# Reordering vector-engine evictions and output transposes inside one batch of a 16-head attention

## Chip, cores and metric

The kernel runs on one core of a Trainium2 chip. The metric is the device time of one execution in microseconds (us). Names of engines: PE is TensorE, DVE is VectorE, ACT is ScalarE, POOL is GpSimd, SP is SyncE.

## The reference

Four blocks follow one another on x (16 batches, 128 positions, 128 features): a first cross attention with box relations, a nested attention, a second cross attention with a relative bias, and a mixture of experts. The change lies in the first one only. Cut to what matters:

```
g   = relu(einsum('bnmd,hd->bhnm', emb(boxes), Wg) + bg)        # 16 heads, 128 x 128 each
q,k,v = (layernorm(x) @ Wq.T + bq), (ctx @ Wk.T + bk), (ctx @ Wv.T + bv)   # 16 heads of 64
a   = einsum('bhqd,bhkd->bhqk', q, k) / sqrt(64)
mn  = softmax(log(clip(g, 1e-6)) + a, axis=-1)
out = einsum('bhqk,bhkd->bqhd', mn, v).reshape(b, nq, 1024)
x   = x + tanh(g_xattn[0]) * (out @ Wo.T + bo)
```

All of it is float32.

## The kernel before

Everything stays on the chip. The first attention walks over 16 batches; each batch has four groups g = 0..3 of four heads. Each engine runs a `body(b, par, known, it)` of its own with the four groups written out by hand, and the engines meet only through semaphores, which count jobs. Batches 2 to 9 run in a loop of two bodies, the others are unrolled (`known` is the batch number there). The work is software pipelined: body b computes the scores of batch b, projects q, k and v of batch b+1, finishes the output of batches b-1 and b-2, and prepares the box relations of batches b+2 to b+5.

The jobs that matter, with the line at which the profile shows them:

- On PE: `job_g` (relation weights of b+1, matmuls of 512 columns into banks D and T), `job_t` (four transposes of the probabilities, L1909), `job_qk` and `job_v` (projections of b+1, into A and D), `job_pv` (probabilities times values into bank O, two groups behind), `job_ot(n, half)` (four transposes of half of the finished output `Os` into the bank bY1, shown as T, L1934), `job_y` (output projection, 16 matmul instructions into the same bank), `job_s(b, half)` (scores of two groups into S0 and S1), and `job_h` (transpose of the normalized x, L1864). Apart from L1909, L1934 and L1864 all are shown at the helper's line L1859.
- On DVE: `top` (negated maximum of the scores, L1780), the product of relation weights and exponentials into `Pe` (L1805), `evict_v` (L1729), `evict_k` (L1735), `evict_o` (a reciprocal L1745 and a product L1747, from bank O into `Os`), `evict_ot` (copy of the transposed output, L1752), `evict_y` (gate and residual into X, L1756 and L1758), and the reduction of angles: `turns`, `whole` (L1661), `turns_off` part 0 (L1666) and part 1 (L1669).
- On ACT: the exponentials of a group (four instructions, L1584), the copy of the transposed probabilities `PT` (L1590), `evict_g` (L1563), `evict_qk` (L1554), and in g = 2 `sines` with a table load ahead of the sine and one ahead of the next exponential (L1546 to L1548).
- On POOL: `relations` (two instructions of 512 elements, L1497 and L1501), which waits for `turns_off` part 0.
- On SP: 16 transfers per batch that spread the relation weights (L1431), started by `evict_g`.

The order within a body is written by hand, and an engine executes its own list strictly in that order. The waits around the change:

```
job_ot(n, 0): Oe of group 1 of n, ye of n-1        job_ot(n, 1): Oe of group 3 of n, evict_ot(n, 0)
job_pv(b, g): PT of g, evict_o of the group before
job_s(b+1, 0): evict_k of b+1, exponentials of (b, 3)
relations(b+5): turns_off part 0 of b+3
```

`job_ot`, `job_y` and half of `job_g` share one bank, so `job_ot(n, 1)` can't begin before `evict_ot(n, 0)` has emptied it.

Of the kernel before, what the change touches and what calls it, by code (L numbers as in the profile page):

```python
# [37 lines left out]
LAST = B - 1  # L38
# [86 lines left out]
def build_program(nc, A, out, stop=99):  # L125
    ctx = ExitStack()
    with ctx:
# [98 lines left out]
        for st in (NEST, REL):  # L226
            n = st.name
# [38 lines left out]
        def tile(i):  # L266
            return KR[:, i // 8, 128 * (i % 8):128 * (i % 8) + 128]
# [19 lines left out]
        first, behind, w0, w1, w_slot = (tile(5)[:, 16 * i:16 * i + 16] for i in range(5))  # L287
# [26 lines left out]
        def vjob(b, i):  # L314
            return 2 + i if isinstance(b, int) and b < 0 else b * 5 + (6 + i)


        def xrow(n):
            return X[:, bass.ds(n, 1), :].rearrange("p a d -> p (a d)")
# [1297 lines left out]
        def _(dve):  # L1617
# [32 lines left out]
            def bound(n, par):  # L1650
                dve.wait_ge(s_absb, n + 1)
                V_.tensor_scalar(F[par], F[par], kind[:, 4:5], None, ALU.max).then_inc(s_abs, 1)
# [10 lines left out]
            def turns_off(n, par, part):  # L1663
                if part == 0:
                    dve.wait_ge(s_t2, n + 1)
                    V_.scalar_tensor_tensor(R[par], Kb, -TURN_HI, F[par], ALU.mult, ALU.add).then_inc(s_c2, 1)  # L1666
                else:
                    dve.wait_ge(s_c2, n + 1)
                    V_.scalar_tensor_tensor(R[par], Kb, -TURN_LO, R[par], ALU.mult, ALU.add).then_inc(s_redc, 1)  # L1669
# [68 lines left out]
            def evict_o(b, g):  # L1738

                while g < 0:  # L1740
                    g += 4
                    b = b - 1
                OA = bO[:, 0:4 * (DK + 1)].rearrange("p (j c) -> p j c", j=4)
                dve.wait_ge(s_Of, b * 4 + (g + 1))
                V_.reciprocal(rs[:, g, :], OA[:, :, DK]).then_inc(s_rs, 1)  # L1745
                dve.wait_ge(s_rs, b * 4 + (g + 1))
                V_.tensor_tensor(Os[:, 4 * g:4 * g + 4, :], OA[:, :, 0:DK],  # L1747
                                 rs[:, g, :].unsqueeze(2).to_broadcast([128, 4, DK]), ALU.mult).then_inc(s_Oe, 1)

            def evict_ot(n, half):  # L1750
                dve.wait_ge(s_ot, n * 2 + (half + 1))
                V_.tensor_copy(OTs[:, 4 * half:4 * half + 4, :].rearrange("p t q -> p (t q)"), bY1[:, :]).then_inc(s_ote, 1)  # L1752

            def evict_y(n):
                dve.wait_ge(s_y, n + 1)
                V_.scalar_tensor_tensor(xrow(n), bY1[:, 0:128], gates[:, 0:1], xrow(n), ALU.mult, ALU.add).then_inc(s_ye, 1)  # L1756
                dve.wait_ge(s_ye, n + 1)
                V_.tensor_tensor(xrow(n), xrow(n), bob[:], ALU.add).then_inc(s_x1, 1)  # L1758
# [26 lines left out]
            def body(b, par, known, it):  # L1785
                for g in range(4):
                    u = b * 4 + g
                    first = known == 0
                    more = known is None or known < LAST
                    if g == 3 and not first:  # L1790
                        evict_ot(b - 1, 0)
                    if g == 2 and known not in (0, 1):
                        evict_y(b - 2)
                    if g % 2 == 0:
                        top(b, g + 1)
                    if not (first and g < 3):
                        evict_o(b, g - 3)
                    if g == 1 and (known is None or known + 3 <= LAST):
                        prep(b + 3, 1 - par)
                    if g == 0 and (known is None or known + 2 <= LAST):  # L1800
                        norm(b + 2, par)
                    dve.wait_ge(s_exp, u + 1)
                    if g % 2 == 0:
                        dve.wait_ge(s_gd[g // 2], (b + 1) * GD)
                    V_.scalar_tensor_tensor(Pe[g % 2][:], G[par][:, 4 * g:4 * g + 4, :], GMIN, Pe[g % 2][:], ALU.max,  # L1805
                                            ALU.mult).then_inc(s_P, 1)
                    if g == 3 and not first:
                        evict_ot(b - 1, 1)
                    if more:
                        evict_v(1 - par, g, vjob(b, g))  # L1810
                        evict_k(b + 1, 1 - par, g)
                    two, three, four = (known is None or known + n <= LAST for n in (2, 3, 4))
                    if g == 0 and two:
                        clamp(b + 2, par)
                    if g == 0 and four:
                        magnitude(b + 4, par)
                    if g == 1 and four:
                        bound(b + 4, par)
                    if g == 1 and three:
                        turns(b + 3, 1 - par)  # L1820
                    if g == 3 and three:
                        turns_off(b + 3, 1 - par, 1)
                    if g % 2 == 1 and (more or g < 3):
                        top(b + (g + 1) // 4, (g + 1) % 4)
                    if g == 2 and three:
                        whole(b + 3)
                        turns_off(b + 3, 1 - par, 0)
                    if known is not None and known >= B - 2:
                        start_nest(4 * (known - (B - 2)) + g)
                if known is None or known + 2 <= LAST:  # L1830
                    evict_h(par, vjob(b, 4))
# [23 lines left out]
        def _(pe):  # L1855
# [17 lines left out]
            def job_qk(n, par, g, hjob, half):  # L1873
                if g == 0:
                    pe.wait_ge(s_Ve, hjob + 1)
                    pe.wait_ge(s_ctx[par], (half + 1) * 16)
                wait(pe, s_ke, n * 4 + g)
                for i in range(2):
                    t = 2 * g + i
                    mm(bA[:, 128 * i:128 * i + 128], WqT[:, 128 * t:128 * t + 128], hTs[par][:])  # L1880
                for i in range(2):
                    t = 2 * g + i
                    last = mm(bA[:, 256 + 128 * i:384 + 128 * i], WkT[:, 128 * t:128 * t + 128], ctxS[par][:])
                last.then_inc(s_qk, 1)
# [41 lines left out]
            def job_ot(n, half):  # L1926
                pe.wait_ge(s_Oe, n * 4 + (2 * half + 2))
                if half == 0:
                    wait(pe, s_ye, n)
                else:  # L1930
                    pe.wait_ge(s_ote, n * 2 + 1)
                for i in range(4):
                    t = 4 * half + i
                    last = nc.tensor.transpose(bY1[:, 128 * i:128 * i + 128],  # L1934
                                               Os[:, 2 * t:2 * t + 2, :].rearrange("p h d -> p (h d)"), ident[:])
                last.then_inc(s_ot, 1)
# [30 lines left out]
            def body(b, par, known, it):  # L1967
                first = known == 0
                more = known is None or known < LAST
                for g in range(4):  # L1970
                    if g < 2 and more:
                        job_g(b + 1, 1 - par, g)
                    if g == 3 and not first:
                        job_ot(b - 1, 1)
                    if not (first and g == 0):
                        job_t(b, g - 1)
                    if more:

                        job_qk(b + 1, 1 - par, g, 1 if first else vjob(b - 1, 4), it + par)
                    if more:  # L1980
                        job_v(b + 1, 1 - par, g, vjob(b, g), it + par)
                    if not (first and g < 2):
                        job_pv(b, g - 2, par)
                    if g == 1 and more:
                        pe.wait_ge(s_Ge, b * 4 + 8)
                    if g == 1 and known not in (0, 1):
                        job_y(b - 2)
                    if g == 2 and not first:
                        job_ot(b - 1, 0)
                    if g == 1:  # L1990
                        job_s(b, 1, par)
                    elif g == 3 and more:
                        job_s(b + 1, 0, 1 - par)
                    if known is not None and known >= B - 2:
                        start_nest(4 * (known - (B - 2)) + g)
                if known is None or known + 2 <= LAST:
                    job_h(b + 2, par, vjob(b, 4))
# [116 lines left out]
```

## Time and profile before

| | us |
|---|---|
| median of 3 runs | 845.05 (844.13 to 846.25) |
| profiled execution, its own time | 845.96 |
| span of the profiled execution | 844.0 |
| PE busy | 700.6 (83%) |
| DVE busy | 518.2 (61%) |
| ACT busy | 466.6 (55%) |
| POOL busy | 219.9 (26%) |

The first attention takes about the stretch from 56 to 450 us. A busy PE is not PE at its peak: matmuls are pipelined, and the granted clock (the column PEclk) may be half of the full one. So the stretch is best read batch by batch, with the clock beside it.

### The profile page before, as it was taken

The page shows a single profiled execution, that of the slowest core. Times are in us where ns is not written, and L with a number is a line of the kernel's source. Part 1 is how long each engine was busy: PE and PEld are TensorE (multiplying, and loading weights), DVE is VectorE, ACT ScalarE, POOL GpSimd, SP SyncE. Part 2 cuts the span into 40 slices and gives each one's busy share as a digit, 9 for nine tenths or more (in the row PEclk, how much of TensorE's full clock was granted, in tenths as well). Part 3 has the DMA queues.
Part 4 walks back from the last instruction along what each step waited for, and adds up shares of the span by engine and source line. Part 5 has one row for each costly group of instructions (what it writes and reads, how often), then busy time and mean ns, then how long its engine had stood idle before and what let it go on. Part 6 is the DMA issues. An engine that isn't in the chain of part 4 may idle for free.

```text
span 844.0 us, 15451 instructions
## 1 busy us (share of the span) xinstructions
PE 700.6 (83%) x4652; PEld 555.6 (66%) x4652; DVE 518.2 (61%) x1608; ACT 466.6 (55%) x1349; POOL 219.9 (26%) x324
## 2 busy tenths in 40 slices
PE   0556989899999999999778999999999999983760
PEld 0244677777777777777665677677778777882550
DVE  4543567776666766665654777856786776853210
ACT  3145567776666655766434778757765565740220
POOL 2311011110111101000132556322233434424244
PEclk9987799999999999999989999989997797975895
DMA  7212122222222222222203600000000000001322
GB/s 265 76 36 44 38 54 49 48 53 53 53 53 41 42 44 43 45 54 50 51 1 137 178 0 0 1 8 8 8 7 17 17 17 12 7 4 50 62 22 19
DMA packets 57121, 37.29 MB, mean 44 GB/s; under 512 B 6981, under 2 KB 54510, under 8 KB 56432
## 3 DMA queue, kind: packets, MB, share of 16 engines
q1 hardware_dynamic: 53744, 34.55, 17.1%
q0 software_dynamic: 3328, 2.13, 1.8%
q8 instruction: 25, 0.41, 0.2%
q14 instruction: 24, 0.20, 0.1%
HBM read 15.63 MB, written 5.32 MB: 25 GB/s over the span
## 4 chain that ended last, share of the span: by engine, by line
PE 61%; DVE 13%; issue 7%; ACT 6%; DMA 5%; SPq 5%; POOL 2%; DVEq 0%; ACTq 0%; POOLq 0%
PE D L1859 10%; PE A L1859 6%; PE O L1859 5%; PE O L1005 4%; PE S L631 4%; PE T L1859 4%; PE S L1859 4%; PE T L1909 3%; PE O L631 3%; PE S L1005 3%; SPq L1431 3%; DMA out_dram<-pad 3%; PE T L1934 2%; DVE nmx L1780 2%; PE T L1048 2%
## 5 line engine op out<-in xcount | busy, mean ns | idle before, releaser
L1584 ACT ACTIVATE Pe<-S,nmx 128x128 f32<-128x128 f32 x256 | 73.4, 377 | 90.9 <-DVE nmx L1780 90.7
L834 ACT ACTIVATE kZ<-kZ,nmx 128x128 f32<-128x128 f32 x256 | 81.8, 394 | 59.9 <-DVE nmx L908 59.9
L1859 PEld LDWEIGHTS O<-Vs,PT 128*128 128x128 f32 x512 | 67.0, 195 | 24.3 <-ACT PT L1590 12.2
L1859 PE MATMUL D<-pad,Wblk 32*128 32x512 f32 x128 | 70.7, 675 | 12.4 <-ACT Gc L1563 11.7
L1859 PE MATMUL O<-Vs,PT 128*128 128x65 f32 x512 | 67.1, 275 | 13.9 <-ACT PT L1590 6.2
L1005 PEld LDWEIGHTS O<-pad,PT 128*128 128x128 f32 x512 | 68.8, 209 | 7.2 <-issue 5.9
L1005 PE MATMUL O<-pad,PT 128*128 128x9 f32 x512 | 68.5, 261 | 4.9 <-DVE valM L917 4.5
L1859 PE MATMUL T<-pad,Wblk 32*128 32x512 f32 x128 | 70.7, 675 | 0.0
L1780 DVE TENSOR_REDUCE nmx<-S 128x4 f32<-128x512 f32 x64 | 43.6, 686 | 36.6 <-PE S L1859 36.6
L1805 DVE SCALAR_TENSOR_TENSOR Pe<-G,Pe 128x512 f32<-128x512 f32 x64 | 43.8, 684 | 34.0 <-ACT Pe L1584 30.6
L1590 ACT COPY PT<-T 128x512 f32<-128x512 f32 x63 | 37.4, 593 | 45.0 <-PE T L1909 45.0
L778 POOL TENSOR_TENSOR pad<-rowM,hm_rel 128x512 f32<-128x512 f32 x32 | 32.6, 1039 | 112.8 <-ACT rowM L812 112.8
L1506 POOL TENSOR_TENSOR rstd<-mv,epst 128x1 f32<-128x1 f32 x16 | 7.7, 479 | 174.7 <-DVE mv L1714 174.7
L1497 POOL TENSOR_TENSOR pad<-valM,valN 128x512 f32<-128x512 f32 (+1 forms) x16 | 17.6, 1098 | 127.4 <-DVE pad L1666 116.7
L1729 DVE TENSOR_TENSOR Vs<-D,bvb 128x256 f32<-128x256 f32 x64 | 27.0, 421 | 38.7 <-PE D L1859 38.7
L1859 PE MATMUL A<-hTs,WqT 128*128 128x128 f32 x256 | 46.9, 314 | 4.1 <-DVE kZ L1735 4.0
L1735 DVE TENSOR_TENSOR kZ<-A,bk 128x256 f32<-128x256 f32 x64 | 26.9, 420 | 37.2 <-ACT qS L1554 37.2
L1909 PEld LDWEIGHTS T<-ident,Pe 128*128 128x128 f32 x256 | 32.6, 158 | 25.8 <-issue 22.0
L1554 ACT ACTIVATE qS<-A,bq 128x128 f32<-128x128 f32 x128 | 41.0, 384 | 13.5 <-PE A L1859 13.5
L429 ACT ACTIVATE kZ<-S,nmx 128x128 f32<-128x128 f32 x128 | 45.7, 389 | 3.2 <-DVE nmx L569 3.2
L1909 PE MATMUL T<-ident,Pe 128*128 128x128 f32 x256 | 47.0, 313 | 0.2 <-DVE Pe L1805 0.2
L901 DVE TENSOR_TENSOR kZ<-S,pad 128x512 f32<-128x512 f32 x64 | 41.0, 682 | 9.2 <-PE S L1005 8.6
(239 smaller groups left out, 1817.7 us busy)
## 6 DMA issues: line engine op xcount, KB each, us to landing
G<-Gc SPq DMA_DIRECT2D x256, 64.0 KB
ctxS<-ctxT_dram SPq DMA_DIRECT2D x32, 64.0 KB, 2.2
slot_rows<-blank SPq DMA_DIRECT2D x1, 1048.0 KB, 7.7
pad<-slot_rows SPq DMA_DIRECT2D x8, 131.0 KB, 2.8
pad<-rel_bias_dram SPq DMA_DIRECT2D x1, 1024.0 KB, 4.9
pad<-mask_dram SPq DMA_DIRECT2D x1, 1024.0 KB, 7.0
G<-W_e_dram SPq DMA_DIRECT2D x1, 1024.0 KB, 9.0
G<-V_e_dram SPq DMA_DIRECT2D x1, 1024.0 KB, 12.5
```

The lines of the kernel that those rows point to most:

```text
L429: last = nc.scalar.activation(P4[at][:, j, :], bS[g % 2][:, 128 * j:128 * j + 128], ACT.Exp, bias=nmx[:, g % 2, j:j + 1], accum_out=sums[: ...
L631: return nc.tensor.matmul(o, l, r, start=start, stop=stop)
L834: last = nc.scalar.activation(P4[g][:, j, :], P4[g][:, j, :], ACT.Exp, bias=nmx[:, g % 2, j:j + 1])
L901: V_.tensor_tensor(P4[g][:], bS[g % 2][:, :].rearrange("p (j k) -> p j k", j=4), bias1[:, 4 * g:4 * g + 4, :], ALU.add).then_inc(st.s_add, 1)
L1005: return nc.tensor.matmul(o, l, r, start=start, stop=stop)
L1554: last = nc.scalar.activation(qS[par][:, t, :], bA[:, 128 * i:128 * i + 128], ACT.Identity, bias=bq[:, t:t + 1], scale=DK ** -0.5)
L1584: last = nc.scalar.activation(Pe[g % 2][:, j, :], bS[g % 2][:, 128 * j:128 * j + 128], ACT.Exp, bias=nmx[:, g % 2, j:j + 1])
L1590: nc.scalar.copy(PT[(g - 1) % 2][:].rearrange("p j q -> p (j q)"), bP[:, :]).then_inc(s_Te, 1)
L1780: V_.tensor_reduce(nmx[:, g % 2, :], bS[g % 2][:, :].rearrange("p (j k) -> p j k", j=4), AX.X, ALU.max, negate=True).then_inc(s_mx, 1)
L1805: V_.scalar_tensor_tensor(Pe[g % 2][:], G[par][:, 4 * g:4 * g + 4, :], GMIN, Pe[g % 2][:], ALU.max, ALU.mult).then_inc(s_P, 1)
L1859: return M(o, l, r, start=start, stop=stop)
L1909: last = nc.tensor.transpose(bP[:, 128 * j:128 * j + 128], Pe[g % 2][:, j, :], ident[:])
```

## The change

On DVE, `evict_o(b, -1)` (last group of the batch before) and `evict_y(b - 2)` move from g = 2 to the end of g = 1, ahead of `top(b, 2)`. `evict_ot(b-1, 0)` moves from the start of g = 3 to g = 2, behind `evict_k`. In g = 3 `evict_ot(b-1, 1)` moves ahead of the product into `Pe`, behind `evict_o(b, 0)`, and `turns_off` part 0 moves from the end of g = 2 to behind it. On PE, `job_ot(b-1, 1)` moves from the start of g = 3 to behind `job_t` and `job_qk` of that group. No instruction is added or taken away, and no wait is changed.

```diff
@@ vector engine, body
-                    if g == 3 and not first:
-                        evict_ot(b - 1, 0)
-                    if g == 2 and known not in (0, 1):
-                        evict_y(b - 2)
+                    two, three, four = (known is None or known + n <= LAST for n in (2, 3, 4))
                     if g % 2 == 0:
                         top(b, g + 1)
-                    if not (first and g < 3):
+                    if g == 3 or not (first or g == 2):
                         evict_o(b, g - 3)
+                    if g == 3 and not first:
+                        evict_ot(b - 1, 1)
+                    if g == 3 and three:
+                        turns_off(b + 3, 1 - par, 0)
...
                     V_.scalar_tensor_tensor(Pe[g % 2][:], G[par][:, 4 * g:4 * g + 4, :], GMIN, Pe[g % 2][:], ALU.max,
                                             ALU.mult).then_inc(s_P, 1)
-                    if g == 3 and not first:
-                        evict_ot(b - 1, 1)
                     if more:
                         evict_v(1 - par, g, vjob(b, g))
                         evict_k(b + 1, 1 - par, g)
-                    two, three, four = (known is None or known + n <= LAST for n in (2, 3, 4))
+                    if g == 2 and not first:
+                        evict_ot(b - 1, 0)
...
                     if g == 3 and three:
                         turns_off(b + 3, 1 - par, 1)
+                    if g == 1 and not first:
+                        evict_o(b, -1)
+                    if g == 1 and known not in (0, 1):
+                        evict_y(b - 2)
                     if g % 2 == 1 and (more or g < 3):
                         top(b + (g + 1) // 4, (g + 1) % 4)
                     if g == 2 and three:
                         whole(b + 3)
-                        turns_off(b + 3, 1 - par, 0)
@@ tensor engine, body
-                    if g == 3 and not first:
-                        job_ot(b - 1, 1)
                     if not (first and g == 0):
                         job_t(b, g - 1)
                     if more:
                         job_qk(b + 1, 1 - par, g, 1 if first else vjob(b - 1, 4), it + par)
+                    if g == 3 and not first:
+                        job_ot(b - 1, 1)
                     if more:
                         job_v(b + 1, 1 - par, g, vjob(b, g), it + par)
```

## Rows read from the trace of the kernel before

**Rows 1.** Waits of PE from 100 to 440 us: us, times, longest.

```profile
PE T L1934 <- DVE OTs L1752: 19.1, 15, 1.7
...
PE O L1859 <- DVE Os L1747: 5.6, 5, 2.5
```

**Rows 2.** Busy time batch by batch, then granted clock, DMA share, GB/s.

```profile
112.99:135.97 22.98, 20.57 (x163) 16.50 (x163) 15.98 (x43) 15.41 (x37) 3.17 (x4) 1.00 0.28 55
...
158.29:181.19 22.90, 20.77 (x163) 16.77 (x165) 15.98 (x43) 15.32 (x37) 3.17 (x4) 1.00 0.25 49
181.19:204.65 23.46, 21.45 (x161) 17.81 (x157) 16.16 (x43) 15.41 (x37) 3.17 (x4) 0.93 0.26 52
204.65:228.59 23.94, 21.96 (x162) 18.10 (x161) 16.16 (x41) 15.41 (x37) 3.17 (x4) 0.93 0.24 48
...
371.99:395.44 23.45, 21.93 (x162) 18.05 (x162) 13.12 (x32) 14.86 (x36) 0.00 (x0) 0.93 0.24 49
395.44:419.82 24.38, 21.77 (x162) 17.95 (x163) 14.82 (x44) 11.37 (x33) 2.70 (x8) 0.93 0.24 45
```

**Rows 3.** PE in time order, one batch: start, us, idle time before it.

```profile
204.72 0.69 PE L1859 MATMUL D<-pad,Wblk 32*128 32x512 f32 x1
...
215.90 1.16 PE L1859 MATMUL S<-kZ,qS 64*128 64x128 f32 x16
...
218.37 0.60 PE L1859 MATMUL D<-WvT,ctxS 128*128 128x256 f32 x2
219.75 1.10 PE L1859 MATMUL O<-Vs,PT 128*128 128x65 f32 x8 [0.78 <-DVE Os L1747]
...
222.49 1.11 PE L1934 MATMUL T<-ident,Os 128*128 128x128 f32 x4 [1.20 <-DVE OTs L1752]
...
225.95 0.60 PE L1859 MATMUL D<-WvT,ctxS 128*128 128x256 f32 x2
...
227.31 1.16 PE L1859 MATMUL S<-kZ,qS 64*128 64x128 f32 x16
...
228.67 0.69 PE L1859 MATMUL D<-pad,Wblk 32*128 32x512 f32 x1
```

**Rows 4.** PE in time order, an earlier batch at full clock.

```profile
128.26 1.10 PE L1859 MATMUL O<-Vs,PT 128*128 128x65 f32 x8 [0.78 <-DVE Os L1747]
...
131.00 0.66 PE L1934 MATMUL T<-ident,Os 128*128 128x128 f32 x4 [1.20 <-DVE OTs L1752]
...
132.82 0.60 PE L1859 MATMUL D<-WvT,ctxS 128*128 128x256 f32 x2
...
134.19 1.16 PE L1859 MATMUL S<-kZ,qS 64*128 64x128 f32 x16
```

**Rows 5.** Two stretches of rows 3, columns as in rows 2.

```profile
218.85:222.50 3.65, 1.67 (x14) 1.32 (x13) 3.58 (x10) 3.62 (x7) 0.39 (x1) 1.00 0.40 87
222.50:225.85 3.35, 3.35 (x16) 3.35 (x17) 1.31 (x4) 2.91 (x7) 1.69 (x2) 0.50 0.41 75
```

**Rows 6.** DVE in time order, the batch of rows 3.

```profile
217.09 0.69 DVE L1780 TENSOR_REDUCE nmx<-S 128x4 f32<-128x512 f32 x1 [1.64 <-PE S L1859]
...
219.43 0.68 DVE L1805 SCALAR_TENSOR_TENSOR Pe<-G,Pe 128x512 f32<-128x512 f32 x1
```

**Rows 7.** ACT in time order, the batch of rows 3.

```profile
217.81 1.14 ACT L1584 ACTIVATE Pe<-S,nmx 128x128 f32<-128x128 f32 x4 [3.55 <-DVE nmx L1780]
...
219.97 1.28 ACT L1546 ACT_TABLE_LOAD   x1
...
223.82 1.14 ACT L1584 ACTIVATE Pe<-S,nmx 128x128 f32<-128x128 f32 x4
```

**Rows 8.** DVE and POOL in time order, in the nested attention.

```profile
503.42 0.17 DVE L533 TENSOR_TENSOR rs<-rs,wide 128x4 f32<-128x4 f32 x1
...
506.09 1.04 POOL L350 TENSOR_TENSOR Gc<-valM,hm_nest 128x512 f32<-128x512 f32 x1
...
506.76 0.39 DVE L533 TENSOR_TENSOR rs<-rs,wide 128x4 f32<-128x4 f32 x1
```

## The prediction

> **What bounds the kernel now.** I read the page first for busy times. PE leads with 83% of the span, so the question in the first attention is what PE waits for. The list of PE's waits answers it: the longest is the second half of the output transposes, which waits for DVE's copy of the first half, 15 times and 19.1 us in all; the product with the values waits for DVE's `Os` too, 5.6 us [rows 1]. Then I cut the stretch at each first maximum of a batch. Batches 2 to 4 take 68.20 us together, from 112.99 to 181.19, at full granted clock (2.4 GHz), which is 22.7 each; batch 5 takes 23.46, and batches 6 to 12 take 23.9 each with a mean clock of 0.93 (371.99 less 204.65 is 167.34, by 7 is 23.91) [rows 2]. So the same order costs over a microsecond more once the clock dips in each batch.
>
> The order of one batch in time shows where. PE ends its projection at about 218.81 (the next group begins 0.44 behind such a start), and stands until DVE has evicted `Os`, at 219.75: 0.94 us. It does eight matmuls and four transposes, stands again for 1.20 us, and from 222.49 on runs slowly until 225.95 [rows 3]. The granted clock in this slow stretch is 0.50 (1.2 GHz), and just before it PE was busy 1.67 of 3.65 us [rows 5]. The same jobs took 131.00 to 132.82 = 1.82 us at full clock [rows 4], here 3.46, so the dip costs 1.64 us. A batch is therefore 20.13 us of PE work at full clock, 0.94 and 1.20 of standing, and 1.64 of slow clock, together 23.91.
>
> **What the change moves, part by part.** No duration changes; only what stands ahead of what.
>
> The eviction of the last `Os` group and `evict_y` go ahead of `top(b, 2)`. DVE is idle there: it waits 1.64 us for the scores, until 217.09 [rows 6]. The moved work is about 0.6 us for `evict_o` and about 0.7 for `evict_y`, whose `job_y` precedes the scores on PE and is done as the scores begin, 215.90. So `evict_y` runs from about 216.0 to 216.7, and `top(b, 2)` still starts at 217.09: cost nothing, with 0.4 us of cover left. If `evict_y` came later than that, each 0.1 us beyond the cover would delay every later step of the batch by 0.1. In return `top(b, 3)` follows at once, 0.6 us earlier, the product into `Pe` starts when the exponentials end (217.81 + 1.14 = 218.95, instead of 219.43 [rows 6, 7]), and `job_pv(b, 0)` finds its bank free: the 0.94 us go.
>
> Now the transposes. PE does `job_pv` from 218.81, `job_ot(b-1, 0)` from 219.74, then `job_t(b, 2)` at 220.2 (its `Pe` is ready at 219.7, its bank is emptied by ACT at 219.4), `job_qk` at 220.7 (`evict_k` ends at 220.4), and only at 221.6 `job_ot(b-1, 1)`. DVE has copied the first half from 220.4 to 221.1, so the 1.20 us go too. The work from there to the next scores is 134.19 - 128.26 - 1.20 = 4.73 us at full clock [rows 4], in whichever order it stands, and puts PE at those scores at 218.81 + 4.73 = 223.5, where before it came at 227.31.
>
> What is late next: those scores overwrite the banks from which ACT takes the exponentials of group 3, and ACT has its own list: exponentials of group 2, copy, `evict_qk`, a table load of 1.28 us, two sines, a second table load, and the exponentials of group 3, which end at 223.82 + 1.14 = 224.96 [rows 7]. Nothing of that list starts earlier after the change, since `top(b, 2)` does not. So `job_s(b+1, 0)` starts at about 225.03, and PE stands 1.5 us there. The new period goes round by ACT: from scores to scores 225.03 - 215.90 = 9.13, from there to `job_g` 228.67 - 227.31 = 1.36, and from `job_g` to the second scores 215.90 - 204.72 = 11.18 [rows 3], in all 21.67 us. Of the 3.78 us that PE lost, 1.54 stay as the new wait; 2.24 are gained per batch.
>
> DVE in group 3 does `evict_o(b, 0)`, `evict_ot(b-1, 1)` at about 222.2 and `turns_off` part 0 from 222.8 to 223.5 while it would otherwise wait for the exponentials. Behind the product (225.0) it evicts v, k, does part 1, and reaches `top(b+1, 0)` at 226.9, 0.7 us after its scores. The next exponentials then end at 228.8, 0.4 us before ACT could copy the next transposes anyway, so this is hidden.
>
> `turns_off` part 0 triggers POOL's `relations`, two instructions of 1.04 us. They move from 222.1-224.3 to about 223.8-226.0 and now overlap the product of two SBUF tensors at 225.0. In the nested attention such an overlap shows: a DVE product of 128x4 takes 0.17 us alone and 0.39 beside a POOL instruction that ends at 507.13, and it ends 0.02 after it [rows 8]. So DVE is held until POOL is done: at most 1.0 us for the product, of which 0.6 is hidden as said (0.4 on ACT, 0.2 on PE's bank), 0.4 us on the path. From nothing (the product gets there first, by hundredths) to 0.4 in the nine batches 2 to 10 that still have relations, 0 to 3.6 us; I take 2, as the start times are too close to call. The Trainium skill, SBUF — State Buffer, section "SBUF: two separate sides", says that the port pair is an exclusive lock, also against a DVE instruction with two SBUF inputs. By that rule alone, which the row agrees with, the full 3.6 us would be lost and the time would be near 824.
>
> SP's 16 transfers start by `evict_g`, which keeps its place behind `job_g`; they land at about 228.9, and the next `evict_g` comes at 229.6 rather than 231.8, so 0.7 us of cover remain. If that were gone, the delay would count one for one.
>
> **The sum.** Batches 6 to 12: 7 x 2.24 = 15.7. Batches 2 to 4: 68.20 less 3 x 21.67 = 3.2. Batches 5 and 13: 23.46 and 23.45 [rows 2], 1.8 each. Batch 14 has no sines, so PE bounds it: 24.38 [rows 2] less the wait and the dip of the other batches, 1.20 + 1.64, gains 2.8. Batches 1 and 15: 1 together, an estimate: one wait of the longest kind of rows 1, 1.7, and part of it lost again. Together 26.3. Off go 2 for POOL, and 1.5 for three turns of the loop, where PE's queue lags by half a microsecond once it no longer trails in slow clock. 845.96 - 22.8 = 823.2 for a profiled execution; the median of the runs lies 0.9 lower, so 822.
>
> **Rivals.** *The clock still falls* (2 in 10). The one gap of 1.5 us is longer than either old one, and it stands between light jobs. Against: batches 2 to 4 had the same two gaps as later ones and stayed at 1.00 [rows 2, 4], and PE's standing falls from 1.98 in 3.65 us [rows 5] to 1.5. If it falls in half of 13 batches, 6.5 x 1.64 = 10.7 come back: 833; in all of them 843, which with a chance of 1 in 20 more is no measurable change (a measurement of this kernel can tell 0.3%, 2.5 us). The Trainium skill, TensorE: Matmul & The Clock Gate, section "HAM oscillation — how this bites in real kernels", describes a kernel that pays the slow clock anew at each tile because it waits once per tile; by that reading the last case is the one to expect, and the full-clock batches with the same gaps speak against it.
>
> *Slower: the clock stays low twice as long* (3 in 100). If the gap brings 7 us of half clock per batch, 3.5 us of work are lost, 1.2 more than is gained, and 13 batches give about 861. The turning point is 2.24 / 0.5 = 4.5 us of low clock per batch; here it is 3.35 [rows 5].
>
> *More than forecast* (6 in 100): no lag, no POOL loss and a faster end of the stage: 813 to 817.
>
> **Chances.** Forecast, 817 to 828: 0.66. Clock falls in part, 828 to 842: 0.20. All of it comes back: 0.05. Slower: 0.03. Better still: 0.06. The range 815 to 834 leaves out the tail of the clock rival, the two bad cases and part of the best one. Faster by over 0.3% is then 0.92, same 0.05, slower 0.03.
>
> **What would show it.** The wait of L1934 for `OTs` gone; a new wait of `job_s` (PE S) for ACT's `Pe` of about 1.5 us per batch in batches 2 to 13; periods of 21.7 us, up to 22.1 where the product into `Pe` is stretched beside POOL; clock 1.00 in the batches; `top(b, 2)` 0.1 us behind its scores. Wrong would be: periods near 23 with clock 0.93 (the rival), `top(b, 2)` late (cover of `evict_y` gone), ACT waiting for a DMA before `evict_g`.

## The result, and the profile after

The change makes the kernel slower: 872.88 us in the median of 4 runs (870.13 to 879.97) against 845.65 for the kernel before (4 runs), a ratio of 1.0322 with a 95% interval of 1.0281 to 1.0364. The forecast was 822. One kernel's executions can differ by over 1.5%; a ratio is formed only from those within 1.5% of the kernel's fastest, and where just one is left, none is given below. The profiled execution took 879.97 us, its span is 877.9.

First the waits of PE from 100 to 440 us, after (us in total, times, longest), to be read against [rows 1]:

```profile
PE S L1862 <- ACT Pe L1584: 23.0, 13, 1.8
PE D L1867 <- DVE Vs L1729: 3.4, 7, 0.6
PE D L1862 <- issue: 1.5, 3, 0.6
```

The change did to the waits what it says. The 19.1 us behind DVE's `OTs` and the 5.6 behind `Os` are gone, and the scores now wait for ACT's exponentials, 13 times, 1.8 us each. A second wait is new too: L1867 is the transpose of x in `job_h`, and it stands behind the eviction of v. Then the stretches, columns as in [rows 2]: two batches after, then batches 2 to 14 and the rest of the program.

```profile
244.14:270.86 26.72, 24.12 (x161) 19.04 (x159) 16.84 (x42) 15.32 (x37) 3.17 (x4) 0.82 0.21 41
270.86:298.15 27.29, 24.84 (x163) 19.84 (x165) 16.90 (x42) 15.32 (x37) 3.17 (x4) 0.81 0.21 43
112.79:450.65 337.86, 311.66 (x2093) 247.71 (x2092) 211.90 (x526) 194.28 (x475) 34.22 (x48) 0.83 0.22 43
450.65:877.90 427.25, 360.02 (x2224) 283.00 (x2224) 258.94 (x948) 223.46 (x774) 166.25 (x248) 0.86 0.11 29
```

The same two of the kernel before:

```profile
112.99:419.82 306.83, 279.53 (x2093) 229.47 (x2092) 204.48 (x526) 195.04 (x475) 33.44 (x48) 0.94 0.25 48
419.82:844.00 424.18, 357.35 (x2224) 281.93 (x2224) 258.03 (x948) 223.71 (x774) 166.21 (x249) 0.86 0.11 29
```

The 13 batches took 306.8 us and now take 337.9. That is 31.0 of the 33.9 us by which the span grew; what follows them gives 3.1, and what precedes them is 0.2 shorter. A batch lasts 23.9 us before and about 26.0 after, and the granted clock over the batches fell from 0.94 to 0.83. The order of one batch after, PE alone (start, us, idle time before it), against [rows 3]:

```profile
265.62 1.00 PE L1862 MATMUL O<-Vs,PT 128*128 128x65 f32 x8
268.39 1.16 PE L1862 MATMUL S<-kZ,qS 64*128 64x128 f32 x16 [1.77 <-ACT Pe L1584]
270.07 0.48 PE L1867 MATMUL D<-ident,hS 128*128 128x128 f32 x1 [0.51 <-DVE Vs L1729]
270.97 1.21 PE L1862 MATMUL D<-pad,Wblk 32*128 32x512 f32 x1 [0.43 <-issue]
...
274.68 1.11 PE L1912 MATMUL T<-ident,Pe 128*128 128x128 f32 x4
...
286.41 1.16 PE L1862 MATMUL S<-kZ,qS 64*128 64x128 f32 x16
```

And two stretches of it, columns as in [rows 2]:

```profile
265.40:269.80 4.40, 2.38 (x26) 2.05 (x24) 2.79 (x4) 4.34 (x10) 2.08 (x2) 0.99 0.39 75
269.85:280.05 10.20, 9.55 (x33) 6.44 (x35) 5.51 (x15) 4.44 (x13) 0.00 (x0) 0.51 0.11 25
```

PE reaches the scores at 266.6 and stands until 268.39, then twice more, 0.51 and 0.43 us. From 269.85 on it has 1.2 GHz for 10.2 us, [rows 5] showed 3.35. All of `job_g`, the transposes and two projections run slowly: from `job_g` to the next scores it takes 286.41 - 270.97 = 15.44 us, where before it took 11.18 [rows 3]. These 4.26 us are more than the 2.24 that the order was to give.

The other batches look alike. Behind each of the 13 waits for ACT the clock record of the profile has a stretch at 1.2 GHz: seven of 10.2 us and six of 6.8, 113 us together. The kernel before had ten of 3.4 us, 34 together. If all the work in them were bound by PE, half of the difference, some 39 us, would be lost to the clock; against the 31 us found, the order itself would have saved about 8, or 0.6 per batch. That is an estimate, and it is what remains of the forecast's 2.24 without the dip of 1.64.

DVE and POOL in the same batch show the collision that the prediction put at 0.4 us:

```profile
268.28 1.40 DVE L1806 SCALAR_TENSOR_TENSOR Pe<-G,Pe 128x512 f32<-128x512 f32 x1 [1.60 <-ACT Pe L1584]
269.60 0.41 DVE L1729 TENSOR_TENSOR Vs<-D,bvb 128x256 f32<-128x256 f32 x1
```

```profile
268.09 1.04 POOL L1501 TENSOR_TENSOR pad<-pad,scl 128x512 f32<-128x512 f32 x1 [0.17 <-POOL pad L1497]
```

The product takes 1.40 us instead of 0.68 [rows 6]: it is held until POOL ends at 269.13 and needs 0.55 more. The eviction of v follows it in DVE's list, and `job_h`, which uses the same bank, waits for that. The Trainium skill, SBUF — State Buffer, section "SBUF: two separate sides", calls this a lock held for the whole instruction; by that rule, the trace agrees.

### The profile page after: what moved, and what is told of

It is laid out like the page before. It is cut to its first block, busy times and chain, and to the rows that moved or that the text cites. A ratio compares the mean times of both kernels' runs of the same rounds, so it can differ in the third digit from the quotient of the medians.

```text
span 877.9 us, 15451 instructions
## 1 busy us (share of the span) xinstructions
PE 735.4 (84%) x4652; PEld 575.2 (66%) x4652; DVE 527.0 (60%) x1608; ACT 465.6 (53%) x1349; POOL 220.7 (25%) x324
## 4 chain that ended last, share of the span: by engine, by line
PE 59%; ACT 14%; DVE 9%; issue 7%; DMA 4%; SPq 3%; POOL 2%; DVEq 0%; ACTq 0%; POOLq 0%
PE D L1862 12%; PE A L1862 5%; PE O L1005 4%; PE O L1862 4%; PE S L1862 4%; PE S L631 4%; PE T L1862 4%; PE S L1005 3%; PE O L631 3%; PE T L1912 3%; DMA out_dram<-pad 3%; ACT Pe L1584 2%; ACT L1548 2%; ACT L1546 2%; PE T L1048 2%
## 5 line engine op out<-in xcount | busy, mean ns | idle before, releaser
L1862 PE MATMUL D<-pad,Wblk 32*128 32x512 f32 x128 | 93.5, 866 | 12.9 <-ACT Gc L1563 11.3
L1862 PE MATMUL T<-pad,Wblk 32*128 32x512 f32 x128 | 93.5, 866 | 0.0
L1862 PEld LDWEIGHTS O<-Vs,PT 128*128 128x128 f32 x512 | 74.7, 211 | 10.3 <-ACT PT L1590 3.7
L1005 PEld LDWEIGHTS O<-pad,PT 128*128 128x128 f32 x512 | 71.9, 217 | 7.7 <-issue 6.5
L1862 PE MATMUL O<-Vs,PT 128*128 128x65 f32 x512 | 71.4, 287 | 3.6 <-DVE Os L1747 3.6
L1806 DVE SCALAR_TENSOR_TENSOR Pe<-G,Pe 128x512 f32<-128x512 f32 x64 | 51.1, 799 | 36.9 <-ACT Pe L1584 33.3
L1862 PE MATMUL S<-kZ,qS 64*128 64x128 f32 x512 | 41.7, 307 | 25.2 <-ACT Pe L1584 25.2
L1862 PEld LDWEIGHTS D<-pad,Wblk 32*128 32x128 f32 x128 | 29.5, 254 | 43.0 <-issue 29.4
L1862 PEld LDWEIGHTS S<-kZ,qS 64*128 64x128 f32 x512 | 35.2, 206 | 29.6 <-issue 27.4
L1862 PEld LDWEIGHTS A<-hTs,WqT 128*128 128x128 f32 x256 | 41.9, 232 | 9.7 <-DVE kZ L1735 5.7
```

The lines of the kernel that those rows point to most:

```text
L1005: return nc.tensor.matmul(o, l, r, start=start, stop=stop)
L1862: return M(o, l, r, start=start, stop=stop)
```

## Experiments

Theory 1: each step of the reordering works, and the loss is the slow clock behind the one gap. Theory 2: the new waits themselves (ACT, v, the stretched product) cost the time and the clock is a bystander. The totals below are of batches 2 to 14, each from the one profiled execution of its kernel; times of the whole are medians of all runs, ratios with their interval are against the kernel before on the same chip.

| kernel | batches 2 to 14, us | clock | whole, us | ratio |
|---|---|---|---|---|
| before | 306.8 | 0.94 | 845.65 | |
| the change | 337.9 | 0.83 | 872.88 | 1.032 (1.028 to 1.036) |
| fill_full | 289.7 | 1.00 | 836.07 | |
| fill_light | 297.9 | 0.97 | 845.6 | |
| fill_3 | 297.1 | 0.97 | 829.25 | 0.981 (0.977 to 0.986) |
| fill_toff_back | 287.7 | 1.00 | 823.41 | 0.976 (0.970 to 0.981) |
| toff_back | 334.8 | 0.83 | 879.75 | |
| only_o_y | 300.3 | 0.96 | 845.37 | 0.995 (0.990 to 1.001) |
| only_ot | 298.4 | 0.96 | 846.53 | 0.999 (0.994 to 1.004) |
| g_after_qk | 369.4 | 0.79 | 917.86 | 1.086 (1.081 to 1.092) |
| sines_g1 | 281.5 | 0.97 | 818.57 | 0.968 (0.964 to 0.971) |
| before_sines_g1 | 308.0 | 0.94 | 847.94 | 0.999 (0.995 to 1.003) |
| g_in_gap | 281.5 | 0.99 | 817.84 | 0.967 (0.964 to 0.970) |
| sines_v_toff | 280.2 | 0.99 | 813.81 | 0.959 (0.953 to 0.965) |
| g_gap_v_toff | 276.8 | 1.00 | 815.0 | 0.961 (0.957 to 0.964) |
| g_gap_sines | 276.0 | 0.99 | 818.29 | 0.966 (0.961 to 0.970) |
| all_moves | 277.5 | 1.00 | 823.4 | 0.969 (0.965 to 0.973) |

The two columns of times need not agree: outside these batches the profiled executions took from 530 us (fill_full) to 556 (only_o_y), against 537.2 in the kernel before. In that of all_moves it was 551.5, which is why its batches are among the shortest and its whole is not.

**PE kept at work in the gap.**

```diff
                     elif g == 3 and more:
+                        for _ in range(7):
+                            mm(bO[:, 384:512], ident[:], ident[:])
                         job_s(b + 1, 0, 1 - par)
```

> The changed kernel with seven extra products of the identity with itself (128 rows, 128 columns, some 1.5 us at full clock) written into unused columns of bank O just ahead of the first scores of the next batch, so that PE works while it would wait for ACT. The output is the reference's. Theory 1 (the reordering did what it says, and the slow granted clock that follows the one long gap costs 4.4 us per batch): the clock stays at or near 1.00 through the batches, periods fall from 26.2 to about 22 us, the time to 815-830 us. Theory 2 (the new waits themselves cost the time: scores behind ACT 1.8 us, the transpose of x behind the late eviction of v 0.5 us, the stretched product): nothing of that is touched, so 865-880 us.

Measured: 821.34 us in the profiled execution, 835.5 to 838.9 in the others, which is beyond the 815 to 830 expected but far from 865; no trace shows where these lose their 14 to 18 us. Two batches with relations and one without, and PE's waits:

```profile
221.71:244.04 22.33, 21.32 (x177) 18.01 (x175) 16.94 (x42) 15.34 (x37) 3.17 (x4) 1.00 0.26 51
244.04:266.84 22.80, 22.07 (x178) 18.37 (x180) 17.00 (x42) 15.34 (x37) 3.17 (x4) 1.00 0.24 49
311.35:333.11 21.76, 21.60 (x177) 18.18 (x175) 16.30 (x43) 15.34 (x37) 1.09 (x2) 1.00 0.26 51
```

```profile
PE D L1867 <- DVE Vs L1729: 4.8, 9, 0.6
PE O L1862 <- DVE Os L1747: 4.1, 4, 2.5
PE S L1862 <- ACT Pe L1584: 1.9, 12, 0.2
```

Useless work makes the kernel faster. ACT, v and the product are as late as before the filler, and the 13 batches fall from 337.9 to 289.7 us with the clock at 1.00 in all of them. Theory 2 falls: in this execution 48 us of the stage hang on the clock. The period without relations, 21.76, is the forecast one, 21.67.

The filler with three of its seven products, and all seven with 32 rows:

```diff
-                        for _ in range(7):
+                        for _ in range(3):
```

> The changed kernel with three of the seven filler products: about 1.1 of the 1.8 us of the gap stay, and the half microsecond behind the scores too, so in sum what the kernel before had, with the late work of the change. If only the length of the gap decides: clock mostly 1.00 and 820-835 us; if the sum of the standing decides: the clock falls in about half of the batches, 840-860 us.

```diff
-                            mm(bO[:, 384:512], ident[:], ident[:])
+                            mm(bO[:, 384:512], ident[0:32, :], ident[0:32, :])
```

> The same filler with only 32 of the 128 rows of the array, same columns, same count. The output is the reference's. If being busy in the gap is all that matters to the clock: 815-830 us as with the full filler. If it matters what PE does there: the clock falls as before, 865-880 us. Theory 2 expects 865-880 us here too, so it is judged together with the full filler.

Measured: 829.25 and 845.6 us. With three products a gap of 1.1 us stays in each of the 13 batches, and the clock falls in three of them; with the light filler there is no gap ahead of the scores, and it falls in three as well. One batch that keeps the clock and one that loses it, of the kernel with three products, and then of the one with the light filler:

```profile
230.21:252.54 22.33, 20.43 (x169) 17.12 (x165) 16.94 (x42) 15.34 (x37) 3.17 (x4) 0.99 0.25 50
252.54:278.46 25.92, 24.30 (x170) 19.30 (x172) 16.90 (x42) 15.34 (x37) 3.17 (x4) 0.88 0.22 43
```

```profile
199.65:225.75 26.10, 25.51 (x178) 20.35 (x180) 16.90 (x42) 15.31 (x37) 3.17 (x4) 0.87 0.22 43
225.75:248.08 22.33, 21.45 (x177) 18.09 (x175) 16.95 (x42) 15.31 (x37) 3.17 (x4) 1.00 0.26 50
```

With the full filler the same two batches take 22.80 and 22.81 us, so a dip costs 3.1 and 3.3 us here. A shorter stop, or light work in it, makes most of the dips vanish, but not all. More than that these two traces don't say, as each shows one execution. For the light filler my expectation of either all or nothing was wrong.

**Each half of the change alone.** The kernel before with only `evict_o(b, -1)` and `evict_y` moved, and the kernel before with only the transposes, their evictions and `turns_off` moved. The first diff is against the kernel before (the same lines leave their old place in group 2), the second against the changed kernel:

```diff
+                    if g == 1 and not first:
+                        evict_o(b, -1)
+                    if g == 1 and known not in (0, 1):
+                        evict_y(b - 2)
                     if g % 2 == 1 and (more or g < 3):
                         top(b + (g + 1) // 4, (g + 1) % 4)
```

> The kernel before with one half of the change: the last eviction into Os and the residual go ahead of the third maximum; the output transposes and their evictions stay where they were. Theory 1: the wait of 0.8 to 0.9 us per batch goes, the wait of the second transposes for their bank (1.2 us) stays, some 0.3 us of waiting for ACT follows, and whether it wins hangs on the clock: 825 us if it stays up, 845-855 us if the remaining gap brings it down. Theory 2: 1 us per batch is gained, about 832 us.

```diff
+                    if g == 2 and known not in (0, 1):
+                        evict_y(b - 2)
...
-                    if g == 3 or not (first or g == 2):
+                    if not (first and g < 3):
                         evict_o(b, g - 3)
...
-                    if g == 1 and not first:
-                        evict_o(b, -1)
-                    if g == 1 and known not in (0, 1):
-                        evict_y(b - 2)
```

> The kernel before with the other half: the output transposes, their evictions and the first part of the angle remainder moved, the eviction into Os and the residual left behind the third maximum. PE then has two short gaps (0.9 us for Os, some 0.6 us for ACT) instead of one long one, while the late product, the late eviction of v and the wait of the transpose of x are as in the changed kernel. Theory 1: clock mostly up, about 822-830 us. Theory 2: the new waits are all there but for 1 us, about 865 us.

Measured: 845.37 and 846.53 us, neither to be told from the kernel before. Either half shortens the 13 batches of its profiled execution (300.3 and 298.4 us instead of 306.8), and both together lengthen them to 337.9. The effects don't add. The second half alone leaves two shorter stops, 0.64 and 0.94 us; where the clock holds and where it falls:

```profile
227.48:249.43 21.95, 19.66 (x161) 16.11 (x158) 16.58 (x42) 15.34 (x37) 3.41 (x4) 1.00 0.26 51
249.43:275.55 26.12, 24.20 (x165) 18.84 (x167) 16.71 (x42) 15.35 (x37) 3.41 (x4) 0.87 0.22 45
```

Where the clock holds, its batches with relations take 21.95 and 22.86 us in turns, near the forecast; where it falls, in four of the 13, up to 3.3 us more are paid. My 822 to 830 us missed: the whole did not follow.

The first half alone is the more telling one, for it leaves a single stop that is as long as the one of the whole change. It stands elsewhere, ahead of the second transposes; the stop, and the whole of the low stretch that follows it:

```profile
219.69 0.66 PE L1936 MATMUL T<-ident,Os 128*128 128x128 f32 x4 [1.88 <-DVE OTs L1752]
```

```profile
220.99:224.40 3.41, 3.41 (x17) 3.23 (x15) 1.85 (x4) 3.04 (x9) 0.55 (x1) 0.50 0.40 79
```

Twelve of the 13 batches have such a stop, of 1.9 to 2.1 us. The clock falls in seven, and each time for 3.4 us only. So the length of the stop does not explain the loss of the change; its place, or what PE does behind it, has to.

**The collision with POOL, at full clock and at low clock.**

```diff
-                    if g == 3 and three:
-                        turns_off(b + 3, 1 - par, 0)
...
                         whole(b + 3)
+                        turns_off(b + 3, 1 - par, 0)
```

> The changed kernel with the full filler, and the first part of the angle remainder put back to the end of group 2, so that POOL's two relation instructions no longer run beside the product of group 3. At full clock this measures what that collision costs: with the filler alone the periods with relations are 22.3 and 22.8 us and those without 21.75. If the collision is the difference: 21.7 to 22.0 us in all batches, some 6 us less than the filler alone. If loop turns or the transfers are the difference: no change. The other rival of the prediction, 0.4 us per batch: 22.1 to 22.4 us.

> The changed kernel with the first part of the angle remainder back at the end of group 2 and nothing else: the product of group 3 is no longer held by POOL, so the transpose of x does not wait 0.5 us behind the scores, while the gap of 1.8 us ahead of them stays. If the gap alone brings the clock down and the 32-row matmuls behind it are what it has to climb back through: still 7 to 10 us of low clock per batch, 862-875 us. If the second wait is needed for the long low stretch: low stretches of 3.4 us or none, 825-848 us.

With the filler: 823.41 us, and batches 3 to 12 all take 22.0 to 22.1, with relations and without:

```profile
217.85:239.88 22.03, 21.76 (x177) 18.07 (x177) 16.30 (x43) 15.32 (x37) 3.17 (x4) 1.00 0.26 49
305.96:327.99 22.03, 21.76 (x177) 18.07 (x177) 16.29 (x43) 15.31 (x37) 1.09 (x2) 1.00 0.26 51
```

The collision costs (22.33 + 22.80) / 2 - 22.03 = 0.54 us per batch over this order, and 0.8 over the batches of the same kernel that have no relations (21.76). I had 0.4 as its most. The 13 batches gain only 2.1 us by it, not the 6 that I expected, since those without relations take 0.27 longer in this order and the last one 0.96. Without the filler: 859.1 to 887.7 us, 334.8 for the 13 batches, where I expected 862 to 875 for the whole. The wait of `job_h` for v is gone from that trace, and the stop ahead of the scores is down from 1.77 to 1.26 us, but for the last one, with another of 0.27 us shortly before:

```profile
242.11 2.01 PE L1861 MATMUL S<-kZ,qS 64*128 64x128 f32 x16 [1.26 <-ACT Pe L1584]
```

The clock falls all the same behind 12 of the 13 stops, twice for 17.1 us, and those two batches take 29.84. So the gap ahead of the scores is enough without the wait behind it, and it need not be 1.77 us long.

**What stands behind the gap.** The relation matmuls moved behind the projection of q and k in group 0:

```diff
-                    if g < 2 and more:
+                    if g == 1 and more:
                         job_g(b + 1, 1 - par, g)
...
                         job_qk(b + 1, 1 - par, g, 1 if first else vjob(b - 1, 4), it + par)
+                        if g == 0:
+                            job_g(b + 1, 1 - par, 0)
```

> The changed kernel with the gap left as it is, but the first half of the relation matmuls behind the projection of q and k in group 0, so that after the gap come transposes and projections of 128 rows. It asks why the clock stays low 7 to 10 us per batch and not 3.4 as before the change. If the light relation matmuls behind the gap hold it down: low stretches of 3.4 to 7 us, periods 23.5 to 25, 840-858 us. If only the gap with the half-microsecond wait behind it counts: no change, 868-880 us.

Measured: 917.86 us, the worst of all, and the reverse of what I expected. One batch takes 30.7 us. A stretch of it, columns as before:

```profile
281.30:295.30 14.00, 13.98 (x43) 8.39 (x44) 5.08 (x16) 4.78 (x15) 1.09 (x2) 0.50 0.00 0
```

PE is recorded busy in 13.98 of 14.00 us, and the granted clock stays at 1.2 GHz throughout. In that stretch stand the projections of q and k, the relation matmuls of both halves (32 rows), between them the projection of v and the product with the values (65 columns), then four transposes and the next projection. The stops are nearly the same (1.77, 0.51 and 0.25 us in this batch); what follows them is not. The stretch as a whole lasts 17.1 us, and eight batches have one of that length.

**Real work in place of the gap.** Two moves remove the gap by the order alone. The sines with their table loads go to group 1 on ACT, which has idle time there:

```diff
-                    if g == 2 and (known is None or known + 2 <= LAST):
+                    if g == 1 and (known is None or known + 2 <= LAST):
                         sines(b + 2, par)
```

> The changed kernel with one move on ACT: the sines with their two table loads go from group 2 to the end of group 1, where ACT waits 3.5 us for the third maximum. The exponentials of group 3 then end some 3 us earlier, and PE has nothing to wait for ahead of the first scores of the next batch. Theory 1 (the gap and the slow clock behind it are the whole loss): clock 1.00, periods 20.3 to 21 us instead of 26.2, 795-812 us. If the loss had another source than that gap: 850 us or more.

> The kernel before with the same move on ACT (sines in group 1). There ACT was not what PE waited for, so both gaps (0.9 us for Os, 1.2 to 1.4 us for the emptied bank) stay: 840-848 us, and the gain of the same move in the changed kernel is what the reordering was worth.

Or half of the relation matmuls goes ahead of the scores on PE (and out of group 0 of the next body):

```diff
                     elif g == 3 and more:
+                        if known is None or known + 2 <= LAST:
+                            job_g(b + 2, par, 0)
                         job_s(b + 1, 0, 1 - par)
```

> The changed kernel with one move on PE: the first half of the relation matmuls of batch b+2 (1.9 us, 32 rows each) goes ahead of the first scores of batch b+1, where PE waits 1.8 us for ACT, instead of behind the transpose of x. Theory 1: gap filled with real work, clock mostly 1.00, periods 20.3 to 21.5 us, 798-815 us. If it matters that these matmuls are light: the clock falls in some batches, 820-850 us.

Measured: 818.57 and 817.84 us, while the same move of the sines in the kernel before gives 847.94, nothing. So the reordering is worth more than 3% as soon as ACT isn't what PE waits for, and the move of the sines is worth nothing without it. For the relation matmuls that second half is not shown, as their move was not run on the kernel before. Both came out slower than expected with the clock up, 795 to 812 and 798 to 815 us. A batch with the sines moved, and ACT's waits from 110 to 400 us in that kernel:

```profile
217.42:238.34 20.92, 19.66 (x161) 16.17 (x159) 16.32 (x42) 15.43 (x37) 3.66 (x5) 1.00 0.26 52
```

```profile
ACT Gc L1563 <- DMA G<-Gc: 10.7, 11, 1.7
```

The next limit shows: ACT waits for the spread transfers, 11 times. It is the cover of 0.7 us that the prediction gave them. Four combinations followed: with each of the two moves the `evict_v` of group 3 ahead of the product (out of its old place behind it) and the remainder back in group 2, then both moves together, then all four edits:

```diff
+                    if g == 3 and more:
+                        evict_v(1 - par, 3, vjob(b, 3))
                     dve.wait_ge(s_exp, u + 1)
```

> The changed kernel with the sines in group 1, the last eviction of v ahead of the product in group 3 (so the transpose of x does not wait), and the remainder's first part back in group 2. Sines in group 1 alone gave 818.6 us with periods of 20.9 to 21.4 us, and waits of ACT for the spread transfers, up to 1.7 us. If the product and v were still on the path: periods 20.3 to 20.8, 808-815 us. If the transfers now set the pace: no gain, 815-822 us.

> The changed kernel with the relation matmuls in the gap, the last eviction of v ahead of the product in group 3, and the remainder's first part back in group 2. The relation matmuls alone gave 817.8 us with periods of 21.8 us with relations and 21.1 to 21.5 without, the transpose of x waiting 0.4 to 0.7 us for v. Expected 20.9 to 21.3 us per batch, 806-814 us.

> Both remedies at once: sines in group 1, and the first half of the relation matmuls ahead of the first scores. Each alone gave about 818 us. If both only remove the same gap, the sum is no better: 812-822 us; the transfers behind the relation weights start no earlier, so where ACT waits for them the period cannot fall below about 20.5 us.

> Sines in group 1, relation matmuls ahead of the scores, the last v ahead of the product, the remainder's first part back: the four remedies together. Two of the pairs gave 813.8 and 815.0 us. If ACT's wait for the spread transfers sets the pace: 810-818 us, no better than the pairs.

Measured: 813.81, 815.0, 818.29 and 823.4 us, with 276 to 280 us for the 13 batches. The four can hardly be told apart by their intervals, and all of them beat the kernel before by 3 to 4%. The first and the third came out as expected; the second missed its 806 to 814 by 1 us and the last its 810 to 818 by 5. The best median is that of sines_v_toff, 0.959 of the kernel before.

## Why the prediction was wrong

- *The two waits go.* Right. Neither is in the list of waits after.
- *PE meets ACT at the next scores.* Right: 1.5 us forecast, 1.77 found, and the scores follow one another at 295.62 - 286.41 = 9.21 us where 9.13 was worked out.
- *The period is 21.67 us at full clock.* Right where POOL has no relations: 21.76 with the filler.
- *POOL's collision costs 0 to 0.4 us.* Mis-sized, 0.54 to 0.8. The sum followed the late product to ACT and to PE's bank of the relation weights, not to the eviction of v right behind it and to `job_h`, which waits for that.
- *The clock stays up.* This is the step that failed: "the one gap of 1.5 us", weighed against 1.98 us of standing in 3.65 before, was given 2 in 10 for a fall in half the batches at 1.64 us each. It falls in all of them, and a fall costs 3 to 5 us, half of its 6.8 or 10.2 us. The price was taken from a dip that [rows 5] put at 3.35 us, which stands at another place in the order. The rival of the long low clock was written down with its turning point, 4.5 us of low clock per batch, and given 3 in 100. It is what happened: 8.7 us of low clock per batch, and slower by 3.2%, where it gave 861 us.
- *The sum counted the clock as a gain.* Of the 2.24 us per batch 1.64 were a dip that was to vanish. With the clock at 1.00 the 13 batches take 289.7 us in the new order, and batches 2 to 4 of the old order, at full clock as well, took 22.7 each [rows 2], which is 295 for 13. By that the order itself was worth about 0.4 us per batch, by the estimate from the low stretches 0.6; the rest was a bet on the clock. The gain of over 3% needed one of the two further moves.
- *1.5 us for three turns of the loop.* Right: the list of waits after has them as `issue`, 3 times, 1.5 us.
- The Trainium skill, TensorE: Matmul & The Clock Gate, section "HAM oscillation — how this bites in real kernels", tells of a kernel that waits once per tile and pays the slow clock each time. I cited it for a case in which all the gain would come back, and held three batches at full clock against it. In the kernel after there is one wait for ACT per batch and a dip behind each: in that the trace agrees. That kernel's waits are of some 3 to 5 us, though, and here 1.77 was enough. What each dip costs had to be measured.

What stays open: why the low stretch is 3.4 us in the old order, up to 10.2 in the new one and 17.1 with the relation matmuls later. A stop ahead of the transposes gave 3.4 us (the kernel before, only_o_y), one ahead of the scores and the relation matmuls mostly 6.8 and more, and moving these matmuls alone took it to 17.1. That speaks for what PE runs behind the stop, but toff_back has stretches from 6.8 to 17.1 with one and the same order, and no run gives a rule by which to compute them.

## What to carry to other kernels

Don't add up what an order saves before asking where the next stop of PE falls and what runs behind it. Here a single stop of 1.9 us at one place cost nothing against two shorter ones, and a single stop of 1.8 us at another place cost 3% of the kernel. Nor take the price of a dip of the clock from another order: by place it lasted from 3.4 to 17.1 us. Before giving up on an order that loses, fill its gap with useless work: here that told the order from the clock, and it pointed to the two moves, either of which made it 3% faster.

## What the runs showed of the hardware

- The granted clock stayed at 1.2 GHz for 14.0 us in which PE was recorded busy for 13.98. A recorded busy PE was no sign here that its clock would rise.
- The length of a stop did not settle how often the clock fell. Ahead of the scores it fell behind each of 13 stops of 1.77 us, behind 11 of 12 of 1.26 us (with 0.27 before), and in 3 batches of 13 with 1.05; ahead of the transposes behind 7 of 12 of 1.9 us or more. A low stretch lasted 3.4 us there, and up to 17.1 behind the scores.
- A DVE product of two SBUF tensors started beside a POOL instruction shows the hold as its own duration: 1.40 us instead of 0.68.
